# Short products of a fused graph network and expert kernel widened to 128 rows with zeros

**Profiler page.** The page is one execution under the profiler, slowest core; times in us unless marked ns, Lnnn a source line. Parts: engine busy times, 40 slices in busy tenths (PEclk is TensorE's granted clock), DMA queues, the critical chain, the costliest instruction groups (busy, mean ns, idle before and its releaser), DMA issues.

```text
span 1206.1 us, 37583 instructions
## 1 busy us (share of the span) xinstructions
PE 1077.2 (89%) x9577; PEld 808.9 (67%) x9578; DVE 947.3 (79%) x3565; ACT 758.3 (63%) x1784; POOL 691.6 (57%) x762
## 2 busy tenths in 40 slices
PE   3999999898989899999999669999999499999994
PEld 2777776663965555555555438888888488888884
DVE  4688888758537788888888757899989478999985
ACT  2788777777436677767667526666666256666663
POOL 4155555400623788888888853666666435666664
PEclk9999999999999999999999889999999899999997
DMA  6966666538675678787784128888788356554562
GB/s 171 234 199 211 204 219 205 193 134 215 177 223 169 176 198 205 200 198 189 194 205 140 54 80 184 215 215 206 195 226 216 99 105 136 129 129 112 128 132 64
DMA packets 288541, 207.56 MB, mean 172 GB/s; under 512 B 149959, under 2 KB 265138, under 8 KB 288466
## 3 DMA queue, kind: packets, MB, share of 16 engines
q1 hardware_dynamic: 270962, 161.52, 52.5%
q0 software_dynamic: 17504, 45.13, 11.9%
HBM read 94.56 MB, written 88.67 MB: 152 GB/s over the span
## 4 chain that ended last, share of the span: by engine, by line
PE 56%; DVE 11%; issue 11%; DMA 9%; POOL 8%; SPq 3%; ACT 2%; DVEq 0%; POOLq 0%; ACTq 0%
PE bank L1655 8%; PE bank L1656 7%; PE bank L1657 7%; DMA routed<-work,spare 6%; PE bank L1670 4%; PE bank L1669 4%; PE bank L1671 3%; POOL routed L839 3%; PE bank L1466 3%; DVE spare L1038 2%; PE bank L1434 2%; PE bank L1453 2%; PE bank L1449 2%; DVE slots L1095 2%; DVE spare L1213 2%
## 5 line engine op out<-in xcount | busy, mean ns | idle before, releaser
L997 ACT ACTIVATE slots<-bank 128x256 f32<-128x256 f32 x426 | 163.0, 383 | 191.6 <-PE bank L1657 180.7
L1655 PE MATMUL bank<-slots,spectral 128*128 128x256 f16 x852 | 235.0, 276 | 24.8 <-DMA slots<-joined 13.3
L1656 PE MATMUL bank<-slots,spectral 128*128 128x256 f16 x852 | 234.1, 275 | 0.0
L1657 PE MATMUL bank<-slots,work 128*128 128x256 f16 x852 | 234.0, 275 | 0.0
L1337 DVE SCALAR_TENSOR_TENSOR slots<-bank,slots 128x256 f32<-128x256 f32 x426 | 178.7, 420 | 68.0 <-ACT slots L997 60.9
L874 POOL DMA_INDIRECT joined<-work,slots x142 | 138.4, 974 | 105.8 <-issue 62.6
L874 POOL DMA_INDIRECT out_dram<-work,slots x142 | 137.5, 968 | 102.2 <-issue 56.1
L1343 DVE TENSOR_TENSOR slots<-slots 128x256 f16<-128x256 f32 x426 | 176.7, 415 | 1.5 <-issue 1.5
L1002 ACT ACTIVATE slots<-slots 128x256 f16<-128x256 f32 x426 | 174.2, 409 | 4.5 <-DVE slots L1337 4.5
L1669 PE MATMUL bank<-spectral,slots 128*128 x852 | 152.2, 220 | 6.6 <-DVE work L1361 5.3
L839 POOL DMA_INDIRECT routed<-work,spare x128 | 134.7, 1052 | 33.2 <-issue 30.7
(11 more groups left out here) (273 smaller groups left out, 2919.5 us busy)
## 6 DMA issues: line engine op xcount, KB each, us to landing
saved_states<-slots SPq DMA_DIRECT2D x32, 768.0 KB, 4.7
slots<-saved_states SPq DMA_DIRECT2D x32, 768.0 KB
work<-routed SPq DMA_DIRECT2D x71, 260.0 KB
xring<-in_x_dram SPq DMA_DIRECT2D x64, 256.0 KB, 3.0
work<-joined SPq DMA_DIRECT2D x71, 130.0 KB
conv_spectrum<-xring SPq DMA_DIRECT2D x33, 256.0 KB, 2.4
work<-in_adj_dram SPq DMA_DIRECT2D x32, 256.0 KB, 3.6
work<-conv_spectrum SPq DMA_DIRECT2D x32, 256.0 KB
```

The costliest lines, as they stand in the source:

```text
L997: act.activation(act1[c], h1_of(st, 0, c), ACT.Silu, scale=1.0 / WS).then_inc(act1_ready, 1)
L1655: pe.matmul(o, hi[:, at], xh, start=True, stop=False)
L1656: pe.matmul(o, hi[:, at], xl, start=False, stop=False)
L1657: ins = pe.matmul(o, lo[:, at], xh, start=False, stop=True)
```

**Starting point.**

| | before |
|---|---|
| median of 3 runs | 1212.74 us (1210.02 to 1222.41) |
| the profiled execution's own time, and its span | 1207.88 us, 1206.1 us |
| busy in the span | TensorE 1077.2 us (89%), DVE 947.3 (79%), ScalarE 758.3 (63%), GpSimd 691.6 (57%) |
| TensorE busy, 100 to 125 us / 500 to 525 us | 23.56 / 23.49 of 25 us |
| DVE busy, the same stretches | 21.73 / 20.86 of 25 us |
| granted clock, the same stretches | 1.00 / 1.00 |
| L1449 (2 rows, 512 columns) | 64 products, mean 392 ns |
| L1538 (128 rows, 512 columns) | mean 378 to 379 ns |
| L1562 (24 rows, 128 columns) | 128 products, mean 224 ns |
| L1560, L1561 (128 rows, 128 columns) | 128 products each, mean 219 ns |
| start of L1560 to start of L1561, in the gate loop | 501.35 to 501.41: 0.06 us |
| chain that ended last, 353.65 to 383.96 us | nearly all TensorE |
| chain that ended last, 390 to 665 us | issue 25.7%, DMA routed<-work,spare 22.5%, POOL routed 9.0%, then DVE |
| period of a group in the graph loop | 7.04 us in some groups, 7.5 us in others (DVE's L1095 took 0.69 us at 106.21, and 1.36 us at 120.77, where GpSimd was at work beside it) |

**Task.**

```python
xn = layernorm(x)
# conv branch
h = relu(bn1(conv1d(xn, conv1_w, width 1)))            # over channels
h = bn2(conv1d(h, conv2_w, width 17, pad 8))           # along the nodes
x_conv = relu(h + xn)
# message branch
s = xn @ w_se.T + b_se                                 # 3 channels
dist = |s_n|^2 + |s_m|^2 - 2 s_n.s_m
A = exp(-dist) * adj
msg = relu(xn @ w_msg.T + b_msg)
x_nmp = A @ msg
# GRU cell on [x_conv, x_nmp] with state xn, then the residual
x = x + gru([x_conv, x_nmp], xn)
# mixture of experts: 8 experts, top 2, H = 341
t = layernorm(x)
x = x + sum_top2 gate * ((silu(t @ w1.T) * (t @ w3.T)) @ w2.T)
```

**Patch.** The bias rows' tensor grows from 2 to 128 partitions and is zeroed by GpSimd at the start, before the vector engine writes its two rows; the product at L1449 takes all 128 partitions of it and of `ones`. The table's last block, whose rows from 24 on are zeros already, is taken with its 128 partitions, and so is `yrest`; its two buffers become one area that GpSimd zeroes once, in the frequency stage behind unit 14 of 34, and SyncE waits for that before the gate loop's loads, which write 24 rows as before. The matmuls are as many as before, with the same columns.

```diff
--- before.py
+++ after.py
@@ -125,7 +125,7 @@
         spare_tail = sb("spare_tail", [P, 2 * P])
         forward = sb("forward", [P, LF])
         table = sb("table", [P, table_np.shape[1]], F16)
-        back_h, back_l, back_rest = table[:, 0:P], table[:, P:2 * P], table[0:3 * LR, 2 * P:3 * P]
+        back_h, back_l, back_rest = [table[:, n * P:(n + 1) * P] for n in range(3)]
         blocks_h, blocks_l = [table[:, 3 * P + n * LF * OB:3 * P + (n + 1) * LF * OB].rearrange("p (j o) -> p j o", o=OB) for n in range(2)]
         ident = sb("ident", [P, P])
         tri = sb("tri", [P, P], F16)
@@ -136,7 +136,7 @@
         wseh = sb("wseh", [P, 67], F16)
         wsel = sb("wsel", [P, 67], F16)
         routerT = sb("routerT", [P, NE])
-        bias_rows = sb("bias_rows", [2, 2, P], F16)
+        bias_rows = sb("bias_rows", [P, 2, P], F16)
         enum = sb("enum", [P, NE])
         half = sb("half", [P, GB])
         scale16 = sb("weight_scale", [P, 1])
@@ -233,6 +233,7 @@
         c2ring = [carve(OB * TAPS) for _ in range(C2R)]
         NWR = 4
         NW = -(-(NFREQ - 2) // 2)
+        YREST_FREE = 14
         neg = [carve(2 * P).bitcast(F16).rearrange("p (h f o) -> p h f o", h=2, f=2) for _ in range(NWR)]
         yst = [xring[:, l, :, :].rearrange("p b c -> p (b c)").bitcast(F16).rearrange("p (r h o) -> p r h o", h=2, o=P) for l in range(LANES)]
         c2blocks = -(-P // OB)
@@ -242,7 +243,8 @@
         c2Tl = [spare_tail[:, (n + 2) * P // 2:(n + 3) * P // 2].bitcast(F16) for n in range(2)]
         carve = carver(work[:, 0:LF * P - 3 * EW // 2])
         yg = [carve(W, F16).rearrange("p (b h o) -> p b h o", h=2, o=P) for _ in range(2)]
-        yrest = [carve(W // 2, F16).rearrange("p (b o) -> p b o", o=P) for _ in range(2)]
+        yrest_both = carve(W, F16)
+        yrest = [yrest_both[:, n * W:(n + 1) * W].rearrange("p (b o) -> p b o", o=P) for n in range(2)]
         ysum = carve(W)
         y = carve(W)
         yh = carve(W // 2, F16)
@@ -393,6 +395,7 @@
         table_ready = sem("table_ready")
         packed_ready = sem("packed_ready")
         fill_landed = sem("fill_landed")
+        yrest_zeroed = sem("yrest_zeroed")
         twice_ready = sem("tile_twice_ready")
         twice_ps = sem("tile_twice_ps")
 
@@ -690,6 +693,7 @@
                     for half_w, src in ((wh, staged[0]), (wl, staged[1])):
                         sp.dma_start_transpose(half_w[:, some].unsqueeze(1), src[some, :]).then_inc(expert_landed, 16)
 
+            sp.wait_ge(yrest_zeroed, 1)
             gates_loop(sp, gates_body, -1)
 
             sp.wait_ge(routed_landed, 1)
@@ -762,6 +766,7 @@
             for c in range(TOPK):
                 link(pool.tensor_scalar(carry[:, c, :], enum[:, :], 1.0, float(REGION // P), ALU.add, ALU.mult))
             link(pool.memset(wseh[:, :], 0.0))
+            link(pool.memset(bias_rows[:, :, :], 0.0))
             link(pool.memset(zeros[:, :], 0.0))
             pool.memset(wsel[:, :], 0.0).then_inc(s_const, 1)
 
@@ -819,6 +824,8 @@
                     pool.wait_ge(unit_ps, u - NWR + 1)
                 nf, first = frequencies(u), unit_rows(u)[1]
                 pool.tensor_scalar(neg[u % NWR][:, 0, 0:nf, :], Wh[:, first:first + 2 * nf - 1:2, :], -1.0, None, ALU.mult).then_inc(negh_ready, 1)
+                if u == YREST_FREE:
+                    pool.memset(yrest_both, 0.0).then_inc(yrest_zeroed, 1)
 
             pool.wait_ge(unit_ps, NW)
             for p in range(LANES):
@@ -1072,6 +1079,7 @@
                     dve.wait_ge(s_bias, b[0])
 
                 bm, bh, bl = bmraw[0:2, :, :], bmh[0:2, :, :], bml[0:2, :, :]
+                dve.wait_ge(s_const, 1)
                 dve.wait_ge(shift_ps, 1)
                 step(dve.tensor_copy(bmraw[0:2, 1, :], bank[5][0:2, 0:P]))
                 step(dve.tensor_scalar(bm, bm, WS, None, ALU.mult))
@@ -1079,7 +1087,7 @@
                 step(dve.tensor_tensor(bl, bm, bh, ALU.subtract))
                 step(dve.tensor_scalar(bl, bl, ident[0:2, 1:2], None, ALU.mult))
                 step(dve.tensor_scalar(bm, bh, ident[0:2, 0:1], None, ALU.mult))
-                dve.tensor_tensor(bias_rows[:, :, :], bm, bl, ALU.add).then_inc(s_bias, 1)
+                dve.tensor_tensor(bias_rows[0:2, :, :], bm, bl, ALU.add).then_inc(s_bias, 1)
                 assert b[0] == BIAS_STEPS
 
             def states_body(st):
@@ -1446,7 +1454,7 @@
                         pe.wait_ge(s_bias, BIAS_STEPS + 1)
                     high, low = [w[:, MSG:MSG + 2, :] for w in (gwh, gwl)]
                     for b0 in range(0, GB, 2):
-                        pe.matmul(msg_conv1[:, b0:b0 + 2, :, :], ones[0:2, :], bias_rows[:, :, :].unsqueeze(1).to_broadcast([2, 2, 2, P]), start=True, stop=False)
+                        pe.matmul(msg_conv1[:, b0:b0 + 2, :, :], ones[:, :], bias_rows[:, :, :].unsqueeze(1).to_broadcast([P, 2, 2, P]), start=True, stop=False)
                         for b in (b0, b0 + 1):
                             o = msg_conv1[:, b, :, :]
                             th, tl = xTh[l][:, b * P:(b + 1) * P], xTl[l][:, b * P:(b + 1) * P]
@@ -1559,7 +1567,7 @@
                         pe.matmul(o, yg[q][:, b, 0, :], back_h, start=True, stop=False)
                         pe.matmul(o, yg[q][:, b, 0, :], back_l, start=False, stop=False)
                         pe.matmul(o, yg[q][:, b, 1, :], back_h, start=False, stop=False)
-                        ins = pe.matmul(o, yrest[q][0:3 * LR, b, :], back_rest, start=False, stop=True)
+                        ins = pe.matmul(o, yrest[q][:, b, :], back_rest, start=False, stop=True)
                     ins.then_inc(conv2_ps, 1)
                 if st.has(-4):
                     rest(st, 4)
```

**Estimate beforehand.** TensorE looked like the limit (about 94% and 92% busy), but little of its saving lay on the path: 1 us in the graph loop and 3 us in the first four gate groups, about 4 off 1211, thus 1207 us, between 1197 and 1214.

**Effect.** Change in run time: +1.2%.

The kernel with the change took 1227.23 us (median of 16 runs, 1218.63 to 1236.41), the kernel before 1215.01 us in as many (1206.39 to 1222.41): a ratio of 1.012, 95% interval 1.0097 to 1.0143. It is slower by 12 us, though the trace shows that the widened products saved all the TensorE time they could.

What follows compares the result with a forecast made beforehand.

Steps and rivals of the forecast that it cites:

- The saving of TensorE: Both loops: full-height products save TensorE 0.4 us per group (graph) and about 0.8 us (gate), 13 and 26 us over 32 groups.
- The graph loop: Graph loop: TensorE would finish early and wait for sR from DVE; gain 0 to 0.05 us per group, 1 us in all.
- The step that failed: Steady gate loop: TensorE already waits 0.79 us for picks; the chain is scatters, their DMA and DVE, so nothing gained.
- The 3 us in the first four groups: First four gate groups, 353.65 to 383.96: TensorE is the chain there, so 4 x 0.8 = 3 us gained.
- The rival named: Graph loop: eleven more groups run DVE beside GpSimd, period 7.5 not 7.04 us, costing 5 us: 1213 us; no own chance.
- the sum: Whole kernel: about 4 us less than the usual 1211, thus 1207 us.
- Its 92% for TensorE in the gate loop: Gate loop: TensorE about 92% busy, so it looks like the limit there.

**Why the prediction was wrong.**

**The saving of TensorE was right.** It put 0.4 us per group on the biases' products and 0.8 us on the inverse transform. Measured: two gaps of about 0.1 us vanished at each of the two bias products, and a graph of the inverse transform went from 0.43 to 0.22 us, 0.85 us per group. The gaps lay on both sides of the short product: 0.15 us between starts on each side of the 24 rows, where full height has 0.05 to 0.06. The Trainium skill, TensorEngine Tiling (Array Packing), section Key Properties, says that changing the tiling mode drains TensorE. The trace agrees if a product of few rows among those of 128 counts as such a change, which no run here shows by itself.

**The graph loop was right.** TensorE was to finish early and wait for sR, which DVE computes, and nearly nothing was to be gained. It did: it waited 0.50 us there, and the change of the biases' product alone gave a ratio of 0.9984 (0.9964 to 1.0003).

**The step that failed: "In the steady gate loop TensorE already waits 0.79 us for picks at L1588, and the chain there is scatters, their DMA and DVE: nothing gained."** The picks are the choice of two experts, which DVE makes and TensorE's product at L1588 needs. Nothing was gained, but the step took it that nothing could be lost either, as if the time of an engine that waits were without effect. The main cause of the 12 us lies just there, in TensorE's 0.85 us per group that vanished from the gate loop: with the inverse transform's last product widened alone the kernel took 1.0099 times as long (1.0064 to 1.0133), and with the whole change and 0.86 us of unread products per group ahead of the inverse transform, in place of the gaps, it was back at 0.9995 (0.997 to 1.002). It acts in two ways.

- *TensorE's clock falls.* The wait for the picks grew from 20.8 to 46.1 us over some 25 groups, and TensorE's busy share in the loop sank from 93% to 83%. The granted clock, at 1.00 before, fell to 0.50 seven times for some 3.5 us. A 512-wide product then starts 0.42 us after the last one, not 0.21; the gates come late, ScalarE and DVE wait for them, and the group takes 12.11 to 12.33 us, where the others have a mean of 10.61. Each of the seven falls lies in one such group. Five of them and one group of 11.41 us bring the mean of the 19 groups in the middle of the loop from 10.61 to 11.11 us. With unread products in the wait for the picks, instead of ahead of the inverse transform, the median clock returned from 0.9615 to 0.972, and the ratio went from 1.012 to 1.0066 (1.0041 to 1.009), although those products made the kernel before slower by 0.39%. The Trainium skill, TensorE: Matmul & The Clock Gate, section HAM oscillation, tells of a kernel whose TensorE idles between bursts and drops to half clock again and again. The trace agrees: each of the seven falls came behind a wait for the picks, of 1.93 to 2.88 us, where the longest between 400 and 660 us had been 1.73 before. Here the idle time came from making TensorE faster.
- *The loads go out earlier.* The end of the inverse transform releases SyncE's load of 256 KB for the next group. It went out 0.73 us earlier (8.93 instead of 9.66 us into the group), while the scatter that the next residual add waits for was still under way: 1.22 us behind that scatter's start instead of 1.94. The scatter, issued at the same place in the group, landed after 2.86 us instead of 2.57 (medians), and groups at full clock took 10.61 instead of 10.40 us. With one more wait on SyncE, which put the load back to 9.72 us, the scatter landed after 2.59 us, the groups took 10.50 us, and the ratio went from 1.012 to 1.0058 (1.0033 to 1.0083). The falls of the clock also became fewer in that trace (four instead of seven), so this ratio isn't the load's share alone. With the clock held by unread products, the later loads made no difference to the kernel's time that the intervals show (1.0055 against 1.0066); the gate loop of the traces took 324.8 instead of 327.7 us.

Each remedy alone brought back about half of the loss of the whole kernel, and both together no more (1.0055). In the traces' gate loop both together brought back more than each alone, 14.7 of 19.7 us; the rest lies behind the loop, where it took 11 us more than before in the profiled pair, as it also did in the kernel before with the unread products alone. How the 12 us divide between the two ways is open to a few microseconds, and what the unread products cost in each of these kernels was not measured apart.

**The 3 us in the first four groups** were half there. The prediction took them from the stretch in which TensorE's work was the chain: the loop's third residual add came at 386.39 instead of 387.97 us, 1.6 us earlier, and that was lost in the groups behind.

**The rival named was the wrong one.** It had more DVE instructions running beside GpSimd in the graph loop, and 1213 us. The widened bias product alone showed no loss. The range ended at 1214 us, and the chance of slower was put at 0.06, because the sum asked only which wait ends last and not what TensorE's finishing early would release or let go idle. The sum also started from 1211 us, where 16 runs of the kernel before have a median of 1215.01; that is 4 us of its miss. Its 92% for TensorE in the gate loop isn't in the stretch that it shows (23.49 of 25 us, 94%); nothing hangs on that.

**What doesn't follow the change.** The expert stage, from the first to the last product with w2, took 471.3 us after and 464.3 us before in the profiled pair. It took 472.8 us in the kernel with the gaps filled, whose whole time is that of before, and 465.4 to 476.6 us in the others; this part of the pair's difference isn't explained by the change.

**What to carry to other kernels.**

Time taken from an engine that already waits isn't free of effect. Ask what the event that it now sends earlier releases (here a load that went out while a scatter on the critical chain was still under way), and what TensorE's clock does when the engine idles more. When a widened or shortened product gives nothing in a loop that another engine sets, look at the granted clock of that loop in narrow windows before keeping it.

**What the runs showed that was not expected.**

- The clock fell behind a wait of 2.0 us (501.6 to 503.6) in a loop in which TensorE had mostly 0.4 to 1.0 us of such a wait per group before (1.73 at the longest), and in the profiled execution before it never fell there.
- Four unread products per group, in a wait, cost 0.39% (0.14 to 0.63) in the kernel before. In all four kernels that had them TensorE stood still twice in the expert stage, the first time some 250 us behind the gate loop, by 2.2 to 3.1 and 1.2 to 1.7 us, with no wait in the profile; why was not tried.
- Delaying the loads by one wait on another engine's event, with every other instruction and byte the same, took the ratio from 1.012 to 1.0058. Part of that may be the fewer falls of the clock.
- A load that goes out while a scatter is under way delays its landing more, the sooner it follows: going out 1.22 instead of 1.94 us behind its start went with a landing 0.2 to 0.3 us later (medians), in all three kernels whose loads go out early (2.74 to 2.86 us) against all six whose loads go out late (2.55 to 2.62 us).
